# Four PSUM banks for the chunk products, rstd on GpSimd, and another access pattern for the output's ssp

### What is the reference?

```python
h = x @ W_in
Wij = ssp(f_ij[:, 0, :] @ W_f1 + b_f1) @ W_f2 + b_f2      # f_ij: 20 numbers for each edge
x_ij = h[idx_j] * Wij * f_ij_cutoff
agg = jax.ops.segment_sum(x_ij, idx_i, num_segments=n_atoms)
out = ssp(agg @ W_o1 + b_o1) @ W_o2 + b_o2
y = x + out
result = (y - mean(y)) / sqrt(var(y) + 1e-5)              # over the features
```

### What was edited?

The chunk products take banks 6, 7, 0 and 1 in turn, instead of 6 and 7, from the step after the last group; banks 0 and 1 belonged to the filter of the groups. TensorE then waits for the sum of the chunk four before its own instead of two before. The five small operations of rstd (128x4 each) leave VectorE and become seven on GpSimd, in its list ahead of the store of the batch two before. The output's ssp reads its inputs with a stride of four elements and writes contiguously; before it read contiguously and wrote with a stride of 128 elements.

```diff
+FOUR_FROM = GROUPS + 1
...
+        def chunk_banks(i, c):
+            return 4 if (c >= FOUR_FROM if isinstance(i, int) else loop_region[0] == REGIONS) else 2
+
+        def chunk_bank(i, c, r):
+            return ps[:, (6, 7, 0, 1)[turn(c, r, chunk_banks(i, c))], :]
...
+            def rstd_step(i, c):
+                if not there(i, c):
+                    return
+                b, slot = i * NODE_SLOTS + c, c % NODE_SLOTS
+                r = [rstd[:, slot, k, :] for k in range(6)]
+                pool.wait_ge(r0_done, b + 1)
+                pool.nop(nofuse=True)
+                nc.gpsimd.tensor_tensor(r[2], r[1], r[1], ALU.mult).then_inc(newton, 1)
+                nc.gpsimd.tensor_scalar(r[5], mean_var[:, slot, :, 1], EPS, None, ALU.add).then_inc(newton, 1)
+                pool.wait_ge(newton, b * 6 + 2)
+                pool.nop(nofuse=True)
+                nc.gpsimd.tensor_tensor(r[3], r[5], r[2], ALU.mult).then_inc(newton, 1)
+                pool.wait_ge(newton, b * 6 + 3)
+                pool.nop(nofuse=True)
+                nc.gpsimd.tensor_scalar(r[4], r[3], -0.5, 1.5, ALU.mult, ALU.add).then_inc(newton, 1)
+                pool.wait_ge(newton, b * 6 + 4)
+                pool.nop(nofuse=True)
+                nc.gpsimd.tensor_tensor(r[3], r[1], r[4], ALU.mult).then_inc(newton, 1)
+                pool.wait_ge(newton, b * 6 + 5)
+                pool.nop(nofuse=True)
+                nc.gpsimd.tensor_tensor(r[5], mean_var[:, slot, :, 0], r[3], ALU.mult).then_inc(newton, 1)
+                pool.wait_ge(newton, b * 6 + 6)
+                pool.nop(nofuse=True)
+                nc.gpsimd.tensor_scalar(r[4], r[5], -1.0, None, ALU.mult).then_inc(shift_done, 1)
...
-            over_batches(pool, out_store)
+            def out_step(i, c):
+                rstd_step(i, c)
+                out_store(i, c - 2)
+            over_batches(pool, out_step, lag=2)
...
                 pe.wait_ge(hot_done, k + 1)
-                if needed(k - 1):
-                    pe.wait_ge(sum_done, k - 1)
+                if isinstance(i, int) and c == FOUR_FROM:
+                    pe.wait_ge(ssp_done, GROUPS)
+                free = k - 1 if isinstance(i, int) and c <= FOUR_FROM else k + 1 - chunk_banks(i, c)
+                if needed(free):
+                    pe.wait_ge(sum_done, free)
...
-                nc.vector.scalar_tensor_tensor(out=act1[:, slot, :].rearrange("f (k p) -> f p k", k=4),
-                                               in0=ps_w[:, slot, :].rearrange("f (p k) -> f p k", k=4), scalar=0.0,
-                                               in1=yz[:, slot, :].rearrange("f (p k) -> f p k", k=4),
+                nc.vector.scalar_tensor_tensor(out=act1[:, slot, :].rearrange("f (k p) -> f k p", k=4),
+                                               in0=ps_w[:, slot, :].rearrange("f (p k) -> f k p", k=4), scalar=0.0,
+                                               in1=yz[:, slot, :].rearrange("f (p k) -> f k p", k=4),
                                                op0=ALU.max, op1=ALU.add).then_inc(ssp2_done, 1)
...
-            def rstd_step(i, c):
...
-                dve.wait_ge(r0_done, b + 1)
-                nc.vector.tensor_tensor(r[2], r[1], r[1], ALU.mult).then_inc(newton, 1)
-                dve.wait_ge(newton, b * 4 + 1)
-                nc.vector.scalar_tensor_tensor(out=r[3], in0=mean_var[:, slot, :, 1], scalar=EPS, in1=r[2],
-                                               op0=ALU.add, op1=ALU.mult).then_inc(newton, 1)
-                dve.wait_ge(newton, b * 4 + 2)
-                nc.vector.tensor_scalar(r[4], r[3], -0.5, 1.5, ALU.mult, ALU.add).then_inc(newton, 1)
-                dve.wait_ge(newton, b * 4 + 3)
-                nc.vector.tensor_tensor(r[3], r[1], r[4], ALU.mult).then_inc(newton, 1)
-                dve.wait_ge(newton, b * 4 + 4)
-                nc.vector.scalar_tensor_tensor(out=r[4], in0=mean_var[:, slot, :, 0], scalar=-1.0, in1=r[3],
-                                               op0=ALU.mult, op1=ALU.mult).then_inc(shift_done, 1)
...
-                rstd_step(0, out_batch(i, c, 6))
                 out_ssp(0, out_batch(i, c, 1))
```

More of the change, by code:

```diff
@@ L69 @@
 LAST_STEP = OUT_FROM + (BATCHES + 6) * STEPS_PER_BATCH
+FOUR_FROM = GROUPS + 1
 CLEARS = 10
-assert SPARE >= ATOMS and SECTIONS % 2 == 0
+assert (FOUR_FROM - FIRST - 1) * CHUNKS_PER_GROUP % 4 == 0 and SPARE >= ATOMS and SECTIONS % 2 == 0
 assert 0 <= TILES - REAL_TILES < TILES_PER_GROUP
@@ L199, in gnn_program @@
         mean_var = sb("mean_var", [P, NODE_SLOTS, 4, 2], f32)
-        rstd = sb("rstd", [P, NODE_SLOTS, 5, 4], f32)
+        rstd = sb("rstd", [P, NODE_SLOTS, 6, 4], f32)
         eps_sb = sb("eps_sb", [P, 1], f32)
@@ L679, in add_chunk @@
                 pe.wait_ge(hot_done, k + 1)
-                if needed(k - 1):
-                    pe.wait_ge(sum_done, k - 1)
+                if isinstance(i, int) and c == FOUR_FROM:
[3 more added lines that the diff above has]
+                    pe.wait_ge(sum_done, free)
                 for t in range(TILES_PER_GROUP):
-                    last = nc.tensor.matmul(ps_c[:, turn(c, r, 2), 0:P], chunk[:, turn(c, r, CHUNK_BUFS), t, 0:FEAT],
+                    last = nc.tensor.matmul(chunk_bank(i, c, r)[:, 0:P], chunk[:, turn(c, r, CHUNK_BUFS), t, 0:FEAT],
                                             one_hot[:, turn(c, r, ONE_HOTS), t, :],
@@ L1087, in sum_step @@
                     dve.wait_ge(agg_clear, CLEARS)
-                nc.vector.tensor_tensor(agg_t[:, ds(col, P)], agg_t[:, ds(col, P)], ps_c[:, turn(c, r, 2), 0:P],
+                nc.vector.tensor_tensor(agg_t[:, ds(col, P)], agg_t[:, ds(col, P)], chunk_bank(i, c, r)[:, 0:P],
                                         ALU.add).then_inc(sum_done, 1)
```

### What does the profiler show before the change?

One profiled execution on the slowest core, in us unless ns is written; L12 is line 12 of the kernel. 1 busy time (PEld: TensorE's weight loads), 2 busy tenths in 40 slices (PEclk: granted clock), 3 DMA queues, 4 the chain that ended last, 5 costly groups with the idle time before them and its releaser, 6 DMA issues.

```text
span 2740.3 us, 71270 instructions
## 1 busy us (share of the span) xinstructions
PE 2112.0 (77%) x16068; PEld 1713.1 (63%) x16068; DVE 2344.9 (86%) x8639; ACT 1444.3 (53%) x3604; POOL 1705.9 (62%) x1720
## 2 busy tenths in 40 slices
PE   4676767677776668888888888888888888787775
PEld 4444545444554447777777777777777777677664
DVE  6677777777777779999999999999999999777887
ACT  1555666566666655555555555655555555200454
POOL 4177777777777767777777777777777777400000
PEclk9889888988888889999999999999999999999998
DMA  4623333323333346665666666666656666677663
GB/s 151 216 85 100 92 98 98 97 93 99 94 95 99 92 135 198 185 187 183 186 193 188 187 185 195 194 186 190 192 183 187 184 186 193 191 217 228 186 198 106
DMA packets 237853, 435.17 MB, mean 159 GB/s; under 512 B 48843, under 2 KB 76435, under 8 KB 237667
## 3 DMA queue, kind: packets, MB, share of 16 engines
q1 hardware_dynamic: 179776, 309.51, 39.8%
q0 software_dynamic: 56256, 120.64, 12.3%
q10 hardware_dynamic: 1739, 4.09, 0.4%
HBM read 303.95 MB, written 130.09 MB: 158 GB/s over the span
## 4 chain that ended last, share of the span: by engine, by line
DVE 35%; issue 28%; POOL 16%; PE 9%; DVEq 6%; DMA 4%; ACT 2%; POOLq 0%; SPq 0%; ACTq 0%
POOL slots L502 16%; DVE rank_all L1036 8%; DVE arena L1013 6%; DVE next_slot L1039 5%; PE ps L683 5%; DVE agg_t L1088 4%; DVE arena L1057 4%; DMA slots<-arena,row_idx 3%; DVE arena L1025 2%; DVE row_idx L1048 1%; DVEq L1073 1%; DVE pick_bits L1004 1%; DVEq L1057 1%; PE ps L561 1%; DVEq L1088 1%
## 5 line engine op out<-in xcount | busy, mean ns | idle before, releaser
L502 POOL DMA_INDIRECT slots<-arena,row_idx x1664 | 1662.6, 999 | 643.7 <-issue 510.9
L683 PE MATMUL ps<-arena 128*128 128x128 f32 x5728 | 783.5, 283 | 266.2 <-DVE agg_t L1088 266.1
L683 PEld LDWEIGHTS ps<-arena 128*128 128x128 f32 x5728 | 692.2, 193 | 335.9 <-DVE arena L1057 261.2
L814 ACT ACTIVATE arena<-ps,cut_sb 128x128 f32<-128x128 f32 x1664 | 474.4, 368 | 414.6 <-PE ps L658 413.3
L1036 DVE SCALAR_TENSOR_TENSOR rank_all<-ramp_sb,hi_f,next_slot 128x104 f32<-128x104 f32 x1664 | 533.7, 321 | 64.8 <-DVE row_idx L1048 26.8
L1057 DVE SCALAR_TENSOR_TENSOR arena<-arena,block_low,ramp_sb 128x512 f32<-128x512 f32 x716 | 533.9, 746 | 37.9 <-PE ps L683 19.7
L1039 DVE SCALAR_TENSOR_TENSOR next_slot<-ramp_sb,hi_f,next_slot 128x104 f32<-128x104 f32 x1664 | 536.3, 322 | 0.2
L670 PEld LDWEIGHTS ps<-w_f_sb,arena 128*128 128x128 f32 x3328 | 479.0, 208 | 49.5 <-issue 18.2
L670 PE MATMUL ps<-w_f_sb,arena 128*128 128x128 f32 x3328 | 482.2, 292 | 0.0
L635 PE MATMUL ps<-rbf_in,w_f_sb 128*128 128x512 f32 x832 | 466.8, 644 | 6.8 <-DMA rbf_in<-rbf_t 6.8
L658 PE MATMUL ps<-h_win,pick_bits 128*128 128x128 bf16 x4992 | 387.6, 233 | 0.0
(11 more groups left out here) (109 smaller groups left out, 1088.4 us busy)
## 6 DMA issues: line engine op xcount, KB each, us to landing
arena<-slots SPq DMA_DIRECT2D x716, 264.0 KB
dst_rep_bits<-dst SPq DMA_DIRECT2D x208, 256.0 KB
slots<-arena,row_idx POOLq DMA_INDIRECT x1664
h_win<-h_parts SPq DMA_DIRECT2D x208, 96.0 KB
rbf_in<-rbf_t SPq DMA_DIRECT2D x208, 84.0 KB
h_parts<-agg_t SPq DMA_DIRECT2D x25, 384.0 KB, 3.3
x_in<-x_cols SPq DMA_DIRECT2D x25, 256.0 KB, 4.0
x_in<-x_rows SPq DMA_DIRECT2D x25, 256.0 KB, 2.9
```

The source lines that it names most:

```text
L502: nc.gpsimd.indirect_dma_start(out=slots, out_offset=bass.IndirectOffsetOnAxis(ap=row_idx[:, c % RING, q:q + 1].bitcast(u32), axis=0), in_ ...
L683: last = nc.tensor.matmul(ps_c[:, turn(c, r, 2), 0:P], chunk[:, turn(c, r, CHUNK_BUFS), t, 0:FEAT], one_hot[:, turn(c, r, ONE_HOTS), t, :] ...
L814: last = nc.scalar.activation(h_cut[:, c % 2, q, :], ps_h[:, c % 2, q * FEAT:(q + 1) * FEAT], ACT.Copy, scale=cut_sb[:, ds(group(i, c) * T ...
```

### How fast was the old version?

| what | value |
|---|---|
| time, median of 3 | 2741.65 us (2737.56 to 2742.09) |
| profiled execution: time, span | 2742.21 us, 2740.3 us |
| busy over the span | DVE 86%, PE 77%, POOL 62%, ACT 53% |
| 2420 to 2500 us, chunks alone | 80 us: DVE 61.94 busy, PE 64.74, POOL and ACT 0; DMA share 0.76, 216 GB/s |
| 2600 to 2700 us, chunks and output | 100 us: DVE 89.55 busy, PE 78.03, ACT 48.24, POOL 6.49; DMA share 0.66, 195 GB/s |
| 2700 to 2741 us, the end | 41 us: DVE 23.07 busy, PE 19.40, ACT 19.59, POOL 3.80 |
| PE in a batch's two steps (2612 to 2620 us) | chunk products 1.95 and 2.97 (2.02 in other batches); L698 0.38, L699 1.02, L709 0.38, L711 1.05 |
| VectorE operation of 128x512 from PSUM, unit stride (L1013) | 685 ns, mean of 416 |

### What happened to the run time?

The edit saved 1.7% of the run time.

The kernel with the change takes 2694.99 us (median of 4 runs, 2693.54 to 2697.39); the kernel before takes 2741.87 us with its runs beside them (4 runs, 2737.56 to 2742.5). The ratio is 0.9833, 95% interval 0.9816 to 0.985: 46.9 us less. The profiled execution took 2697.39 us, its span is 2695.5 us.

The account below looks back on a forecast made before the run. VectorE's work was to set chunk steps, VectorE and TensorE about level in output batches; 2741.65 - 17 (chunks alone) - 24 (output batches) + 1 (end) gave about 2701 us, between 2688 and 2718.

Parts of the forecast that it names:

- chunks alone: The 62 steps handling only chunks, after about 2380 us: a step falls from 2.45 to 2.13 us, counted as 17 us gained.
- the output batches: Output stage, laid over the chunk steps: some 22 batches fall from about 8.0 to 6.9 us, gaining 24 us.
- the end: After the last batch: seven dependent GpSimd operations for rstd replace VectorE's 0.85 us, with the store behind; 1 us net lost.
- rstd off VectorE: Output stage: the rstd block of 0.85 us leaves VectorE's list for a batch of 7.85 us.
- The cheaper ssp: Output stage: if only the strided write is dear, the ssp falls from 1.06 to 0.685 us, another 0.37 us a batch.
- TensorE level with VectorE: Output stage: with VectorE at 6.63 us and TensorE at about 6.9 a batch, both come out level; 6.9 us expected.

### Why was the prediction right, and where its terms were off?

The forecast was 2701 us, between 2688 and 2718, as 17 us from chunks alone, 24 us from the output batches, and 1 us lost at the end (2741.65 - 17 - 24 + 1 is 2701.65). Measured were 2694.99 us. By the traces it is 25.4 and 28.1 us gained and 1.4 us lost; the medians differ by about 5 us less than that.

**The main cause.** Four banks instead of two for the chunk products made most of the gain: alone they took the kernel from 2741.19 to 2705.57 us, 35.6 of 46.9 us. They end VectorE's 0.32 us wait for TensorE in each step of two chunks while chunks run alone, a wait that comes from TensorE waiting for a sum to free one of two banks: with the banks alone a step falls from 2.45 to 2.04 us. In the changed kernel, from the last group to the first output batch takes 151.6 us instead of 176.9. Moving rstd (the small operations for one over the standard deviation) to GpSimd gave 8.0 us alone (2733.15 against 2741.19 us), and the rest of the gain, 10.6 us, on top of the banks (2694.96 us, with the ssp as before). The new access pattern of the ssp gave nothing (2694.99 against 2694.96 us).

**Chunks alone: right in its mechanism, too small by 8 us.** The forecast was that the wait goes and VectorE's work sets a step, two chunks, at 2.13 us instead of 2.45. It goes, but the step is 2.04 us: without the wait the second one-hot is issued under the tail of the first, 1.41 us for the pair, another 0.09 us. Of the 20 us from the wait the forecast kept 17, for a DMA share that would rise above 0.76. The share rose to 0.88 (272 GB/s, 2380 to 2514 us) and VectorE has no wait for a load in its steps. That discount was for a limit that wasn't reached.

**rstd off VectorE: right with four banks.** The forecast took the whole block of 0.85 us out of a batch of 7.85 us, since VectorE had no wait there. With four banks and the ssp as before the batch fell to 6.88 us, by 0.97 us. With rstd moved but two banks it fell only to 7.34 us on average, and VectorE had 0.4 us of idle time in a batch that the profile puts to no engine; its cause is open. That this gain needs the banks the forecast didn't say.

**The cheaper ssp: wrong.** The forecast was that only the strided write was dear and the operation would go from 1.06 to 0.685 us. It takes 1.07 us with strided reads and a contiguous write, 1.05 us with contiguous reads and a strided write, and 0.69 us with no stride at all. The stride was moved, not removed, and the operation takes about the same with it on either side; in the batch the new form is 0.11 us dearer (6.99 against 6.88 us). By the Trainium skill, page "SBUF — State Buffer", section "Door 1: The DMA port swizzle", each access that crosses to a new 16-byte line of SBUF pays a penalty. In the new form each read of the SBUF input lies four fp32 elements, 16 bytes, behind the last and so in another line, and this case's 1.07 against 0.69 us agrees; as the input in PSUM has the same stride, the runs don't show which of the two reads costs it.

**TensorE level with VectorE: wrong, and by luck it hid the miss.** The forecast put VectorE's list for a batch at 6.63 us and TensorE's at 6.9 us, and chose 6.9. The measured 6.99 us looks like that, but comes from VectorE, whose ssp stayed dear: with the ssp free of strides the batch is 6.61 us and the kernel 2686.69 us. So TensorE was no bound at 6.9 us. Its operations added up singly (two products of 2.02 us and so on) count seams twice that overlap in the trace: in a batch of 6.61 us it is busy for 6.18.

**Batches beyond the clean ones (those at the full clock, 7.85 us before and 6.99 after): missed.** The forecast took 1.1 us for each of 22 batches, the distance from their mean of 8.0 us to 6.9. Batches of 8.8 us, in which the granted clock was 0.81, entered it only through that mean, and the edges not at all. In the changed kernel the first batch takes 5.01 us and the last but one 5.10. Before they took 8.78 and 8.79 us with the clock fallen in both, and 7.13 and 7.15 us in a second trace at the full clock, so about 2 us of each come from the change at the same clock, and the rest goes with the clock. With the banks alone, at an unchanged clean batch of 7.84 us, edges and slow batches together gave 10.1 us. One batch there had a granted clock of 0.78 and still took 7.84 us: with four banks the fallen clock was not on the path. TensorE had paused 1.86 us or more ahead of the slow batches of the kernel before, but 1.86 us ahead of most batches at the full clock too; why no batch of the changed kernel has a fallen clock is therefore not shown.

**The end: right.** The forecast added 1 us net for seven dependent GpSimd operations and the store. The last batch's normalising waits 1.71 us for GpSimd: the seven operations stand behind a store in the same list and then take 2.3 us one after another. The timeline of the changed kernel:

```profile
2681.97 0.60 POOL L577 DMA_DIRECT2D out<-rbf_in  x1 [0.43 <-issue]
2682.60 0.21 POOL L550 TENSOR_TENSOR rstd<-rstd 128x4 f32<-128x4 f32 x1
...
2684.67 0.23 POOL L566 TENSOR_SCALAR rstd<-rstd 128x4 f32<-128x4 f32 x1 [0.16 <-POOL rstd L563]
2684.93 1.65 ACT L900 ACTIVATE rbf_in<-arena,rstd 128x128 f32<-128x128 f32 x4 [1.71 <-POOL rstd L566]
```

From the last ssp to the end it is 20.2 us instead of 18.8; with rstd alone on GpSimd it is 20.2 us too, and with the banks alone 18.8.

### What carries over to other kernels?

Where the waiting goes round in a circle (TensorE for a sum to free its bank, VectorE for the product), a wait of the engine with the longer list is worth its full length in every step; two more banks removed it here, and with them a batch with a fallen TensorE clock took no longer than the others. Before an access pattern is turned round, compare the operation with one of its size that has no stride: if both forms have one, nothing may be gained. And when a measured period comes close to a floor that was estimated, take something off the engine believed free of it and see whether the period moves: here it did, by 0.38 us.

### What did the runs show that was not expected?

- A GpSimd operation on 128x4 elements takes about 0.20 us alone and mostly 0.69 us, at most 0.75, when it meets a one-hot of VectorE: L554 (the third of the seven) ran from 2568.19 to 2568.88 us, the one-hot from 2568.07 to 2568.82. By the Trainium skill, page "SBUF — State Buffer", section "Who interferes with whom", a VectorE instruction with two SBUF inputs contends with a GpSimd instruction that reads SBUF. The one-hot has two such inputs (the chunk and the ramp), and the trace agrees. The delay lay off the path, as the normalising had a whole batch of time; VectorE's one-hot kept its 0.75 us.
- The scatter on GpSimd is the same instruction in all kernels. From 120 to 990 us it took 986 to 988 ns on average in the three traces without rstd on GpSimd, and 992 to 995 ns in the five with it, although no rstd ran there; from 1000 to 2350 us it was 1008 or 1009 against 1016 or 1017 ns. In the second stretch the pauses between scatters shrank in return (324 to 315 us). Why stays open.
- The gains of the parts add by the medians within their noise: 35.6 us for the banks alone and 8.0 us for rstd alone make 43.6, together they gave 46.2 us (2741.19 to 2694.96). By the traces from the last group's ssp to the end they don't: 35.4 and 12.2 us make 47.6, together 54.5 us. Most of the difference goes with the clean batch, which moving rstd shortens to 6.88 us with four banks and only to 7.34 us with two.
